# Cutting VectorE's two-operand instructions of a graph kernel into pieces of 18 and 4 columns

## The edit

In `iterate`, the subtraction, the multiplication by the weights and the final addition are each issued as several instructions of at most 18 columns (576 elements in a row). 70 columns become four pieces, 61 four, 44 three and 20 two. In `read_ends`, each one-hot build is issued in pieces of four columns (512 elements). The values computed are the same, and VectorE waits for its own results at the same places.

```diff
+CUT = 18
...
+                def cuts(n):
+                    return [(c, min(c + CUT, n)) for c in range(0, n, CUT)]
+
                 for col, n, at, base in steps:
-                    done.inc(V.tensor_tensor(rise(n, at), ends_of(col, n, at), base, ALU.subtract))
+                    ends = ends_of(col, n, at)
+                    for c, d in cuts(n):
+                        done.inc(V.tensor_tensor(rise(n, at)[:, c:d], ends[:, c:d], base[:, c:d], ALU.subtract))
                 v.wait_ge(s_dve, done.value())
                 for col, n, at, base in steps:
-                    done.inc(V.scalar_tensor_tensor(rise(n, at), rise(n, at), 0.0, weights_of(col, n), ALU.max, ALU.mult))
+                    for c, d in cuts(n):
+                        done.inc(V.scalar_tensor_tensor(rise(n, at)[:, c:d], rise(n, at)[:, c:d], 0.0,
+                                                        weights_of(col + c, d - c), ALU.max, ALU.mult))
                 v.wait_ge(s_dve, done.value())
...
-                step(V.tensor_tensor(own, own, u_first[:, 0:n0, :], ALU.add))
+                for c, d in cuts(n0):
+                    done.inc(V.tensor_tensor(own[:, c:d], own[:, c:d], u_first[:, c:d, :], ALU.add))
+                v.wait_ge(s_dve, done.value())
...
                 for lo, hi in parts:
+                    for a in range(lo, hi - 4, 4):
+                        done.inc(V.tensor_tensor(t["hot"][:, a:a + 4], t["p"][:, a:a + 4].unsqueeze(2).to_broadcast([P, 4, P]),
+                                                 iota_p.unsqueeze(1).to_broadcast([P, 4, P]), ALU.is_equal))
+                    lo += (hi - lo - 1) // 4 * 4
                     done.inc(V.tensor_tensor(t["hot"][:, lo:hi], t["p"][:, lo:hi].unsqueeze(2).to_broadcast([P, hi - lo, P]),
                                              iota_p.unsqueeze(1).to_broadcast([P, hi - lo, P]), ALU.is_equal))
```

## What the kernel has to compute

```python
def step(f, _):                       # ten times
    up = jnp.maximum(f[edge_dst] - f[edge_src], 0.0) * sqrt_w
    inf_norm = jax.ops.segment_max(up, edge_src, num_segments=n)
    return (f + jnp.maximum(inf_norm, 0.0), None)
...
x = _layernorm(x + propagated)
feat_src = x * (out_deg ** (-0.5))[:, None]
agg = jax.ops.segment_sum(feat_src[src] + edge_attr, dst, num_segments=N)
x = _layernorm(x + (agg @ weight) * (in_deg ** (-0.5))[:, None] + bias)
```

## Where the time went without the edit

| | before |
|---|---|
| median of the timed runs | 3271.29 us |
| profiled execution, its own time | 3265.57 us |
| its span | 3263.7 us |
| VectorE busy | 2466.0 us (76%), 4732 instructions |
| GpSimd busy | 2399.8 us (74%), 2225 instructions |
| TensorE busy | 468.0 us (14%) |
| ScalarE busy | 155.2 us (5%) |

### One profiled run, no edit

The page is one execution under the profiler, slowest core; times in us unless marked ns, Lnnn a source line. Parts: engine busy times, 40 slices in busy tenths (PEclk is TensorE's granted clock), DMA queues, the critical chain, the costliest instruction groups (busy, mean ns, idle before and its releaser), DMA issues. The chain is left out here.

```text
span 3263.7 us, 17577 instructions
## 1 busy us (share of the span) xinstructions
PE 468.0 (14%) x3241; PEld 426.7 (13%) x3241; DVE 2466.0 (76%) x4732; ACT 155.2 (5%) x264; POOL 2399.8 (74%) x2225
## 2 busy tenths in 40 slices
PE   1100000000001011200000220100000002454555
PEld 1000000000000011200000220100000002454454
DVE  9887888897986579877788666898934613777878
ACT  0000000000000010001000000200100000111111
POOL 7777777777767688677656777878777777777770
PEclk9999999999999995655555655555555556767667
DMA  1123211112971331475433132002112014555553
GB/s 33 23 29 55 24 24 27 27 24 52 29 27 24 94 95 22 97 115 126 143 90 100 31 73 52 21 19 67 31 53 65 26 41 103 145 146 135 145 125 98
DMA packets 370989, 216.88 MB, mean 66 GB/s; under 512 B 257938, under 2 KB 329016, under 8 KB 370872
## 3 DMA queue, kind: packets, MB, share of 16 engines
q0 software_dynamic: 73968, 74.33, 12.6%
q1 hardware_dynamic: 206334, 76.90, 11.7%
q10 hardware_dynamic: 90570, 64.49, 8.0%
HBM read 130.49 MB, written 92.41 MB: 68 GB/s over the span
## 5 line engine op out<-in xcount | busy, mean ns | idle before, releaser
L957 POOL DMA_INDIRECT arena<-in_x_dram,arena x784 | 800.3, 1021 | 261.4 <-issue 255.2
L1152 POOL DMA_INDIRECT arena<-x_d,arena x392 | 409.7, 1045 | 126.3 <-issue 126.3
L981 POOL DMA_INDIRECT arena<-rec_d,e_idx x341 | 387.6, 1137 | 104.0 <-issue 104.0
L1022 POOL DMA_INDIRECT x_d<-arena x325 | 370.6, 1140 | 101.9 <-issue 101.9
L995 POOL DMA_INDIRECT arena<-hist_d,arena x199 | 232.1, 1166 | 107.3 <-issue 59.1
L1480 PE MATMUL ps_all<-arena 128*128 128x128 f32 x1176 | 231.5, 384 | 168.6 <-DVEq L2720 168.6
L1480 PEld LDWEIGHTS ps_all<-arena 128*128 128x128 f32 x1176 | 222.3, 294 | 179.8 <-issue 169.8
L1355 PE MATMUL ps_all<-ident,arena 128*128 128x128 f32 x236 | 63.7, 433 | 826.3 <-DVEq L1561 826.3
L1918 DVE TENSOR_TENSOR ps_all<-arena 128x640 f32<-128x640 f32 (+5 forms) x90 | 103.3, 1148 | 103.7 <-DMA arena<-hist_d,arena 99.3
L989 POOL DMA_INDIRECT arena<-rec_d,arena x100 | 120.6, 1206 | 46.8 <-issue 30.2
L1355 PEld LDWEIGHTS ps_all<-ident,arena 128*128 128x128 f32 x236 | 43.3, 219 | 845.8 <-DVEq L1561 845.8
(11 more groups left out here) (408 smaller groups left out, 2161.7 us busy)
## 6 DMA issues: line engine op xcount, KB each, us to landing
x_d<-arena ACTq DMA_DIRECT2D x48, 520.0 KB, 3.0
arena<-x_d SPq DMA_DIRECT2D x48, 520.0 KB, 3.8
arena<-in_x_dram,arena POOLq DMA_INDIRECT x784
rec_d<-arena ACTq DMA_DIRECT2D x14, 896.0 KB, 9.8
arena<-in_x_dram ACTq DMA_DIRECT2D x48, 256.0 KB, 3.0
out_dram<-arena ACTq DMA_DIRECT2D x48, 256.0 KB, 2.5
hist_d<-arena SPq DMA_DIRECT2D x9, 1120.0 KB, 9.8
arena<-m_d SPq DMA_DIRECT2D x196, 51.0 KB
```

Of the source, the lines that this page charges most:

```text
L957: nc.gpsimd.indirect_dma_start(hidden[h][:, c, a * C:(a + 1) * C], None, x, bass.IndirectOffsetOnAxis(ap=gx[:, a, g * GC + c:g * GC + c + ...
L981: nc.gpsimd.indirect_dma_start(rec[:, REC_AT[k] + c, :], None, rec_d, bass.IndirectOffsetOnAxis(ap=e_idx[:, at:at + 1], axis=0), bounds_ch ...
L1022: nc.gpsimd.indirect_dma_start(x1_d[0:N], bass.IndirectOffsetOnAxis(ap=rec[:, c, 66:67].bitcast(I32), axis=0), rec[:, c, 0:XW], None, boun ...
L1152: nc.gpsimd.indirect_dma_start(got[h][:, c, :], None, x1_d[0:N], bass.IndirectOffsetOnAxis(ap=src_g[:, at:at + 1], axis=0), bounds_check=N ...
```

## Timing with the edit

New time over old: 0.9933, so faster.

| | before | after |
|---|---|---|
| median of the timed runs | 3270.98 us (3269.11 to 3273.7) | 3248.84 us (3247.82 to 3251.12) |
| ratio, with its 95% interval | | 0.9933 (0.9915 to 0.9950) |
| profiled execution, its own time | 3265.57 us | 3251.12 us |
| its span | 3263.7 us | 3249.1 us |
| first row put (L1022, after L1023) | 2010.4 us | 2017.8 us |

The medians here are of four runs each; 3271.29 us above is that of the first three. The change takes 22.1 us off the medians. The two profiled executions differ by only 14.5 us, as that of before was faster than its median and that of after slower; 3.4 us of the later first put are there before the first changed instruction (the same block of layer norms begins at 1186.1 and at 1189.5 us).

What follows compares the result with a forecast made beforehand. GpSimd, issuing one indirect DMA after another until the last row is put, was taken as the bound. Gains of 24 us less about 4 us lost before 1,800 us gave net 20 us: 3251 us, between 3241 and 3267.

Steps and rivals of the forecast that it cites:

- Only the cuts of subtractions and builds help: VectorE's subtractions and one-hot builds: their pieces help GpSimd; pieces of the multiplies and final adds only cost VectorE time.
- The three builds give 11 us: Three one-hot builds of 36 columns on GpSimd's path: about 4.1 us held each, at most 0.5 left, 11 us gained.
- BU's subtractions give 13 us: Class BU's rounds: ten subtractions of 61 columns give 10 us, ten of 44 columns about 3 us.
- The 20-column blocks give nothing: Subtractions of 20 columns on GpSimd's path: cutting them gains nothing.
- BR's 15 us are absorbed: Ten rounds of 70 columns: some 15 us of GpSimd freed, but absorbed since it waits for histories afterwards.
- A piece costs 0.08 us, and about 4 us are lost before 1,800 us: Where VectorE leads, 30 further pieces of final adds and 15 of builds, 0.08 us each, lose about 4 us.
- The rest of the pieces falls where VectorE has slack: Pieces other than those counted before 1,800 us: their cost falls where VectorE has slack.
- the 24 us of the sum: GpSimd's path: gains of 11 us from builds, 10 us from 61-column and about 3 us from 44-column subtractions.

## Review

### Why the prediction was right, and which steps of it were off

The prediction was 3251 us; 3248.84 us were measured. **The main cause is the one it named: GpSimd issues the indirect DMAs that lead up to the last stage, and a VectorE instruction with two SBUF operands holds such a call to its own end.** A call takes 0.98 us alone. Beside a one-hot build of 4.96 us one took 5.02; with the build in nine pieces, none took more than 1.5. Between 2000 and 2420 us the calls were held 67.1 us in sum before and 23.5 us after. The Trainium skill, page "SBUF — State Buffer", section "SBUF: two separate sides", describes this as a port pair that VectorE and GpSimd take exclusively for a whole instruction, with two SBUF inputs on VectorE's side among the cases where the GpSimd instruction reads SBUF; the traces agree, a call ending 0.84 to 0.85 us after the instruction that held it.

"Only the cuts of subtractions and builds help": right. With these cuts alone the kernel was 19.9 us faster (ratio 0.9935), with only the multiplies and final adds cut 5.3 us slower (1.0015, 1.0005 to 1.0025). The reason given, that the multiplies read PSUM, is true only of those of a node's first edge. The others have two SBUF operands and held GpSimd as well, 5.7 us in all before. In the kernel before, beside BU's multiplies of 17 and 2 columns:

```profile
2084.73 0.85 DVE L1921 SCALAR_TENSOR_TENSOR arena<-arena 128x544 f32<-128x544 f32 x2
2084.83 1.46 POOL L1022 DMA_INDIRECT x_d<-arena  x1 [0.30 <-issue]
```

"The three builds give 11 us": mis-sized. Cut alone they gave 7.7 us, and 8.5 us less in holds. The term left one remaining hold of 0.5 us to each build; in the kernel after, two or three calls meet pieces of one build.

"BU's subtractions give 13 us": right in size, in part by luck. Cut alone they gave 14.9 us (ratio 0.9951, 0.9935 to 0.9968). The holds by BU's subtractions fell by 9.5 us (19.4 to 9.9); another 4.8 us were holds by BU's multiplies of 17 columns, which were not cut: the calls now met other instructions. In the whole change the holds by BU's subtractions fell further, to 3.6 us.

"The 20-column blocks give nothing": missed. The holds by the subtractions of the AU blocks fell from 9.0 to 2.8 us in the whole change. That is hardly the work of pieces of 18 and 2 columns: with the same pieces and the multiplies whole they were 7.2 us, and with the subtractions whole and only multiplies and adds cut 3.7 us.

"BR's 15 us are absorbed": right. With BR's subtractions cut on top of the builds, GpSimd's 100 calls beside BR's rounds took 15.7 us less, and its next wait, for ScalarE, grew from 10.4 to 26.1 us; the three waits for history stores stayed at 35 us.

"A piece costs 0.08 us, and about 4 us are lost before 1,800 us": right in size. The forecast read the 0.08 off the overlap of two instructions, which is not a price yet; BU's rounds, with 150 pieces more, took 9.9 us more, 0.07 us a piece. The first put came 7.4 us later in the trace, 3.4 of which stood there before any changed instruction; BR's rounds account for 4.3 us (122.5 to 126.8). The term was made up otherwise, of final adds and builds: the builds took 1.0 us more and this had no effect on when BR's rounds began.

"The rest of the pieces falls where VectorE has slack": this step failed. VectorE finished BU 20.8 us later (2252.5 to 2273.3 us); BU's rounds grew from 142.3 to 152.2 us. GpSimd arrived 33.9 us earlier, and it now waits 18.2 us for BU's finish, which didn't exist before. That was not forecast, nor was its counterpart: holds fell by 43.6 us, not by the 24 us of the sum. 43.6 less 18.2 is 25.4 us, near the forecast sum: a missed gain and a missed wait offset each other, and that the total fits so well is luck. They are partly the same time: while GpSimd waits for the finish, the finish's long instructions can't hold it. With the multiplies and adds whole and everything else cut, the wait was gone, the gathers beside the finish were held instead (13.3 us by its instructions), and the time was within 3 us of the whole change's. When these instructions were cut too, the gathers fell from 57.0 to 42.8 us, and 8.0 us of waiting for VectorE came up; the kernel was then 23.0 us below the one before instead of 19.9, a difference inside the intervals of both.

Left open: why the holds by subtractions were 6.3 us in the whole change, but 16.7, 17.7 and 18.8 us in three kernels with BU's subtractions in the same pieces and whole multiplies. A round of 61 columns lasts 7.3 us in the first and 6.9 us in the others, and the calls come every 1.29 us, so they may meet the pieces at other points; no run varied the round's length alone. With the multiplies whole and the subtractions in pieces of 9 columns the holds were 6.1 us too. That the meeting point counts is seen where the subtractions are whole: with only multiplies and adds cut, the same subtractions of BU held 29.3 us instead of 19.4, and those of AU 3.7 instead of 9.0. So the 5.3 us lost with multiplies and adds alone, mostly longer holds by uncut instructions, may be an effect of such a phase and not of the pieces' cost.

### What to carry to other kernels

Where GpSimd's indirect DMAs set the pace, compare single calls with their undisturbed duration: what is more ends, here, at the end of a VectorE instruction with two SBUF operands. Cutting it returned 8.5 of 12.3 us for the builds and 9.5 of 19.4 us for BU's subtractions; cutting those that read PSUM returned nothing. What is left depends on where the calls meet the pieces, and moves with every change of the rounds' length. Then ask which signal from VectorE GpSimd will meet next if it comes earlier: here the three kernels with the shortest holds (23.5 to 33.0 us) were the ones that waited for VectorE's finish of a class, 8.0 to 18.2 us, and none of them gained more than 23 us. A GpSimd that waits issues no call that could be held, so holds and waits must be summed together and not counted as two gains.

### What the runs showed of the hardware that was not expected

A VectorE instruction with one SBUF source can hold GpSimd too, and here the fast ones did. Timeline before, at the start of BU's rounds (105 columns):

```profile
2077.07 3.65 DVE L1945 TENSOR_SCALAR arena<-arena 128x3360 f32<-128x3360 f32 x1
...
2077.98 0.98 POOL L1022 DMA_INDIRECT x_d<-arena  x1 [0.31 <-issue]
2079.27 0.98 POOL L1022 DMA_INDIRECT x_d<-arena  x1 [0.30 <-issue]
```

And after, where the same line copies 80 columns (2,560 elements, 1.49 us) and then 10:

```profile
2273.48 1.85 DVE L1955 TENSOR_SCALAR arena<-arena 128x2560 f32<-128x2560 f32 x2
2274.21 1.67 POOL L1023 DMA_INDIRECT x_d<-arena  x1 [18.19 <-DVEq L2020]
```

At 1.09 ns an element the copy of 105 columns held no call, in any of the eight kernels; at 0.58 ns that of 80 columns held one until it was done at 2274.97 us, 0.91 us before the call's end. That of BR's 70 columns, at 0.59 ns, did the same in all eight, with the call's end 0.86 to 0.87 us behind its own. A call can also be caught twice. Before:

```profile
2248.89 3.66 DVE L2007 TENSOR_TENSOR arena<-arena,bias_b 128x3360 f32<-128x3360 f32 x1
2249.30 5.01 POOL L995 DMA_INDIRECT arena<-hist_d,arena  x1 [0.30 <-issue]
2252.69 1.85 DVE L1945 TENSOR_SCALAR arena<-arena 128x2560 f32<-128x2560 f32 x2
```

The call does not end 0.85 us after the two-operand instruction, at 2253.40 us, but at 2254.31, 0.12 us after the copy of 80 columns (1.49 us of the 1.85); four of the other kernels show the same call at 5.00 to 5.01 us.

The Trainium skill, page "Advanced Engine Details and Errata", section "VectorE Performance Modes", lists a mode of two elements a cycle that takes both ports and in which VectorE and GpSimd block each other. For the 80 and the 70 columns the traces agree. The same list asks for outermost counts of source and destination that are both even, or odd and equal. The copy of 105 columns ran at about half the speed and held nothing; whether its destination, whose rows of 32 touch, counts as 105 or as 3,360, and so whether the condition was met, no run here shows.
